# A two-layer graph network: in the first layer ACT fetches single rows with a register as offset, eight per group

**Profiler page.** The page is one execution under the profiler, slowest core; times in us unless marked ns, Lnnn a source line. Parts: engine busy times, 40 slices in busy tenths (PEclk is TensorE's granted clock), DMA queues, the critical chain, the costliest instruction groups (busy, mean ns, idle before and its releaser), DMA issues.

```text
span 4192.6 us, 46754 instructions
## 1 busy us (share of the span) xinstructions
PE 2828.2 (67%) x13152; PEld 2512.8 (60%) x13152; DVE 2274.2 (54%) x5592; ACT 880.3 (21%) x1962; POOL 3143.5 (75%) x3330
## 2 busy tenths in 40 slices
PE   3555555555555555555578878787778787878887
PEld 3444444444444444444467778687767777777776
DVE  6444444444444444444556666666566666666666
ACT  2222222222222222222311111111111111111111
POOL 7777777777777777777677777777777777777776
PEclk8766666766666666766666676767676767666667
DMA  4222222222222222222244555445545555555554
GB/s 111 46 46 46 52 46 46 46 52 46 45 46 51 46 46 46 46 52 46 46 129 133 134 137 134 134 132 134 136 134 134 134 136 134 134 134 136 134 133 111
DMA packets 290211, 383.69 MB, mean 92 GB/s; under 512 B 154078, under 2 KB 196735, under 8 KB 289951
## 3 DMA queue, kind: packets, MB, share of 16 engines
q0 software_dynamic: 132864, 251.83, 25.9%
q1 hardware_dynamic: 157087, 128.81, 10.3%
HBM read 360.62 MB, written 19.72 MB: 91 GB/s over the span
## 4 chain that ended last, share of the span: by engine, by line
POOL 57%; issue 28%; PE 12%; DVE 1%; DMA 1%; ACT 0%; DVEq 0%; POOLq 0%
POOL rows L444 57%; PE banks L529 10%; DMA rows<-in_x,src_i 1%; PE banks L507 1%; PE banks L490 0%; PE banks L482 0%; DVE xmax L818 0%; DMA rows<-key_value,src_i 0%; ACT banks L675 0%; PE banks L592 0%; ACT qkv L659 0%; PE banks L498 0%; DVE banks L841 0%; DVE onehot L808 0%; ACT ex L682 0%
## 5 line engine op out<-in xcount | busy, mean ns | idle before, releaser
L444 POOL DMA_INDIRECT rows<-key_value,src_i x1661 | 1571.1, 946 | 527.2 <-issue 505.4
L444 POOL DMA_INDIRECT rows<-in_x,src_i x1661 | 1570.9, 946 | 506.5 <-issue 491.6
L529 PE MATMUL banks<-ex,onehot 128*128 128x192 f32 x3322 | 1011.0, 473 | 873.3 <-issue 868.8
L529 PEld LDWEIGHTS banks<-ex,onehot 128*128 128x128 f32 x3322 | 844.6, 282 | 1029.1 <-issue 1018.0
L592 PE MATMUL banks<-onehot,vals 128*104 128x64 f32 x3322 | 562.9, 337 | 404.4 <-DVE vals L990 403.1
L592 PEld LDWEIGHTS banks<-onehot,vals 128*104 128x104 f32 x3322 | 515.1, 244 | 531.0 <-DVE vals L990 528.1
L921 DVE SCALAR_TENSOR_TENSOR ex<-banks,ex 128x384 f32<-128x384 f32 x416 | 230.3, 554 | 1056.7 <-ACT ex L682 1056.6
L561 PE MATMUL banks<-we_sb,ea 97*128 97x96 f32 x3322 | 621.3, 351 | 0.0
L561 PEld LDWEIGHTS banks<-we_sb,ea 97*128 97x128 f32 x3322 | 604.7, 272 | 0.0
L984 DVE TENSOR_TENSOR prod<-rows,banks 128x384 f32<-128x384 f32 x416 | 230.0, 553 | 636.1 <-DMA rows<-key_value,src_i 617.1
L572 PE MATMUL banks<-qw,onehot_t 128*128 128x192 f32 x1664 | 514.3, 451 | 2.7 <-DMA qw<-query 2.6
(11 more groups left out here) (106 smaller groups left out, 1452.0 us busy)
## 6 DMA issues: line engine op xcount, KB each, us to landing
ea<-in_edge_t SPq DMA_DIRECT2D x415, 192.0 KB
rows<-in_x,src_i POOLq DMA_INDIRECT x1661, 2.5
rows<-key_value,src_i POOLq DMA_INDIRECT x1661
qw<-query SPq DMA_DIRECT2D x832, 24.0 KB
key_value<-qkv SPq DMA_DIRECT2D x24, 400.0 KB, 3.1
x<-in_x SPq DMA_DIRECT2D x7, 672.0 KB, 7.6
query<-qkv SPq DMA_DIRECT2D x24, 192.0 KB, 3.5
out<-outs SPq DMA_DIRECT2D x24, 192.0 KB
```

Source lines behind the costliest of these rows:

```text
L444: pool.indirect_dma_start(out=to[0:n, r, u, :], out_offset=None, in_=table, in_offset=bass.IndirectOffsetOnAxis(ap=src_i[0:n, g * G + u:g ...
L529: last = nc.tensor.matmul(ps_sum0[b], onehot[:, r, u, :], ex[:, b, u, :], start=u == 0, stop=u == n - 1)
```

**Old kernel.**

- time, median of 3 runs: 4195.11 us
- the profiled execution: its time: 4194.33 us
- its span in the profile: 4192.6 us
- POOL busy: 3143.5 us (75%)
- PE busy: 2828.2 us (67%)
- DVE busy: 2274.2 us (54%)
- ACT busy: 880.3 us (21%)
- chain that ended last: POOL rows L444: 57%
- the same chain: issue: 28%
- gathers of the first layer, x1661: 1570.9 us busy, 506.5 us idle before
- gathers of the second layer, x1661: 1571.1 us busy, 527.2 us idle before

**Computes.**

```python
# layer 0, a softmax over the edges of each node and feature
m = relu(feat[src]) + 1e-7
ex = exp(m - seg_max[dst])
msg = segment_sum(ex / segment_sum(ex, dst)[dst] * m, dst)
x = layernorm(x + (feat + msg) @ W + b)
# layer 1, eight heads of 12
score = exp(clip((K[src] * Q[dst] / sqrt(12) * (edge_attr @ We + be)).sum(-1), -5, 5))
h = segment_sum(V[src] * score, dst) / (segment_sum(score, dst) + 1e-6)
x = layernorm(x + h)
```

**Modification.** In every 16th group, from group 25 on (25 groups in all), POOL gathers three tiles and not four. The rows of the fourth tile are fetched by ACT into a buffer of its own (`single`, two of them), eight rows in each of the 16 groups before the one ahead of it: two loads of four registers with node numbers, and eight transfers of one row (384 bytes), each with a register as offset. Their node numbers are loaded ahead by SyncE, one small transfer per tile. ACT takes the RELU of such a group in two instructions.

```diff
--- before.py
+++ after.py
@@ -46,6 +46,10 @@
 HV = HD + 1
 W1 = HEADS * HV
 KV = D + W1
+ROWS = 8
+ROW_STEP = P // ROWS
+ROW_FIRST = R0 + 1 + ROW_STEP
+ROW_TILES = max(0, (NG - 2 - ROW_FIRST) // ROW_STEP + 1)
 TINY = 1e-37
 LIMIT = 64.0
 EPS_MSG, EPS_LN, EPS_Z, CLIP = 1e-7, 1e-5, 1e-6, 5.0
@@ -71,6 +75,16 @@
 
 def stage(c, name):
     return last_group(c) + (WIDE if c < NC - 2 else NEAR)[name]
+
+
+def row_tile(g):
+    if g < ROW_FIRST or (g - ROW_FIRST) % ROW_STEP or (g - ROW_FIRST) // ROW_STEP >= ROW_TILES:
+        return None
+    return (g - ROW_FIRST) // ROW_STEP
+
+
+def gathered(g):
+    return G - 1 if row_tile(g) is not None else tiles_of_group(g)
 
 
 def build(nc, x, src_pt, dst_pt, first, ids, edge_t, w0, wqkv, we, out):
@@ -96,6 +110,8 @@
         sums1 = sb("sums1", [W1, SW])
         rows = sb("rows", [P, R1, G, KV])
         src_i = sb("src_i", [P, NG * G], I32)
+        single = sb("single", [P, 2, D])
+        single_i = sb("single_i", [1, ROW_TILES + 1, P], I32)
         rel = sb("rel", [P, NG, G])
         lane = sb("lane", [P, NG, G])
         base = sb("base", [P, NG], I32)
@@ -185,6 +201,8 @@
         s_wi = sem("s_wi")
 
         s_row = [sem(f"s_row{r}") for r in range(R0)]
+        s_single_i = sem("s_single_i")
+        s_single = [sem(f"s_single{b}") for b in range(2)]
         s_relu = sem("s_relu")
         s_exp = sem("s_exp")
         s_p = sem("s_p")
@@ -366,6 +384,9 @@
                         sp.dma_start(qw[half * WIN:(half + 1) * WIN, r, half * D:(half + 1) * D],
                                      query[bass.ds(node, WIN), :]).then_inc(s_qw[r], 16)
 
+                for i in range(ROW_TILES):
+                    t = (ROW_FIRST + i * ROW_STEP) * G + G - 1
+                    sp.dma_start(single_i[0:1, i, :], ids[t:t + 1, 0:P]).then_inc(s_single_i, 16)
                 for g in range(RE):
                     load_edges(g)
                 for c in range(NC):
@@ -438,8 +459,8 @@
             pool.iota(done_to[:, :], pattern=[[CN, NG // PER + 2], [0, PER]], base=-CN,
                       channel_multiplier=0).then_inc(s_const, 1)
 
-            def gather(g, r, to, table, s):
-                for u in range(tiles_of_group(g)):
+            def gather(g, r, n_tiles, to, table, s):
+                for u in range(n_tiles):
                     n = TAIL_ROWS if g * G + u == ET - 1 else P
                     pool.indirect_dma_start(
                         out=to[0:n, r, u, :], out_offset=None, in_=table,
@@ -448,18 +469,18 @@
 
             pool.wait_ge(s_src[0], 16)
             for g in range(R0):
-                gather(g, g, xr, x, s_row[g])
+                gather(g, g, gathered(g), xr, x, s_row[g])
             pool.wait_ge(s_src[1], 16)
             with pool.If(1 - irregular(pool, POOL_ENGINE)):
                 for g in range(R0, NG):
                     pool.wait_ge(s_sum, min(g - PACE, 2 * (g - R0)) + 1)
-                    gather(g, g % R0, xr, x, s_row[g % R0])
+                    gather(g, g % R0, gathered(g), xr, x, s_row[g % R0])
                 for b in range(2):
                     pool.wait_ge(s_kvw[b], 16 * ((NC + 1 - b) // 2))
                 for g in range(NG):
                     if g >= PACE:
                         pool.wait_ge(s_sum1, g - PACE + 1)
-                    gather(g, g % R1, rows, key_value, s_row1[g % R1])
+                    gather(g, g % R1, tiles_of_group(g), rows, key_value, s_row1[g % R1])
                 pool.nop(nofuse=True)
 
         @block.tensor
@@ -668,11 +689,29 @@
 
             with act.If(1 - irregular(act, ACT_ENGINE)):
                 def relu_rows(g):
-                    b, r, n = g % 2, g % R0, tiles_of_group(g)
-                    act.wait_ge(s_row[r], 16 * G * (g // R0) + 16 * n)
+                    b, r, n, i = g % 2, g % R0, gathered(g), row_tile(g)
+                    act.wait_ge(s_row[r], 16 * sum(gathered(k) for k in range(r, g + 1, R0)))
                     if g >= 2:
                         act.wait_ge(s_p, g - 1)
-                    nc.scalar.activation(ps_relu[b][:, 0:n, :], xr[:, r, 0:n, :], ACT.Relu).then_inc(s_relu, 1)
+                    last = nc.scalar.activation(ps_relu[b][:, 0:n, :], xr[:, r, 0:n, :], ACT.Relu)
+                    if i is not None:
+                        act.wait_ge(s_single[i % 2], 16 * P * (i // 2 + 1))
+                        last = nc.scalar.activation(ps_relu[b][:, n, :], single[:, i % 2, :], ACT.Relu)
+                    last.then_inc(s_relu, 1)
+
+                def fetch_rows(g):
+                    i, lo = (g - R0) // ROW_STEP, (g - R0) % ROW_STEP * ROWS
+                    if g < R0 or i >= ROW_TILES:
+                        return
+                    if lo == 0 and i >= 2:
+                        act.wait_ge(s_relu, ROW_FIRST + (i - 2) * ROW_STEP + 1)
+                    for k in range(0, ROWS, 4):
+                        nodes = nc.values_load_multi_w_load_instructions(
+                            single_i[0:1, i, lo + k:lo + k + 4], engines=[ACT_ENGINE], min_val=0, max_val=NT * P - 1,
+                            skip_runtime_bounds_check_because="ids are node numbers")[1]
+                        for j in range(4):
+                            nc.scalar.dma_start(single[lo + k + j:lo + k + j + 1, i % 2, :],
+                                                x[bass.ds(nodes[j], 1), :]).then_inc(s_single[i % 2], 16)
 
                 def exp_rows(g):
                     b, n = g % 2, tiles_of_group(g)
@@ -694,9 +733,11 @@
                             copy_projected(c, tiles_of_chunk(c) - (c == NC - 1))
 
                 act.wait_ge(s_gneg, 1)
+                act.wait_ge(s_single_i, 16 * ROW_TILES)
                 for g in range(NG):
                     relu_rows(g)
                     exp_rows(g)
+                    fetch_rows(g)
                     node_stages(g - 2)
                 for at in range(NG - 2, NG + 9):
                     node_stages(at)
```

**Estimate beforehand.** The prediction took ACT to become the first layer's bottleneck at 5.4 to 5.5 us per group against POOL's 4.99; 400 groups x 0.5 us add 200 us, giving 4,400 us, with a range from 4,162 to 4,620 us.

**Effect.** Change in run time: +5.4%.

The changed kernel takes 4419.5 us (median of 8 runs, 4417.5 to 4421.03), the kernel before 4194.89 us in the same comparison. The ratio is 1.0535, 95% interval 1.0524 to 1.0547: slower by 224.6 us. The profiled execution took 4418.61 us, its span is 4416.8 us.

What follows compares the result with a forecast made beforehand.

Steps and rivals of the forecast that it cites:

- The mechanism: First layer: ACT's register loads and row transfers make it the bottleneck, POOL waits for the sums; slower, chance 0.65.
- POOL sets the pace before, at 1.25 us per gather, and 25 gathers are worth 31 us.: First layer: POOL never rests, about 4.99 us per group of four; 25 fewer gathers give 31 us if POOL still paces.
- These gathers are worth nothing once ACT is the bottleneck.: First layer: with ACT above POOL's 4.99 us per group, POOL waits for the sums and its fewer gathers gain nothing.
- ACT needs 5.4 to 5.5 us per group.: ACT in 400 first-layer groups: RELU 0.49, node stages 0.30, transfers 4.0 and register loads 0.6 us.
- The rounding up: ACT's excess over POOL's 4.99 us per group, taken as 0.5 us: 400 groups, 200 us more.
- Eight transfers cost 4.0 us, 0.5 us each.: ACT's single-row fetches per group: placed between 4.5 us and 3.0 us for eight at SyncE's prices.
- two prices of SyncE: SyncE's transfers: 0.56 us each with a register offset, 0.32 us for one without.
- Two register loads cost 0.3 us each, an estimate that no row bore out.: ACT's two loads of four registers per group: estimated at 0.3 us each, 0.6 us together.
- The fetching can run on beside the EXP.: ACT per group: transfers overlap the EXP, leaving them about 4.2 us of POOL's 4.99 after RELU and node stages.
- Were a transfer to cost about 0.42 us or less, all would fit.: Rival case for ACT's transfers: they fit its idle time, POOL stays bottleneck, 4,166 us; chance of faster 0.32.
- At 0.56 us each it would be about 4,590 us.: Case where each ACT single-row transfer costs SyncE's register-offset price of 0.56 us: kernel about 4,590 us.
- The wait for the node numbers at the start is nearly hidden.: Start: ACT's first RELU waits for 25 more small loads; eight groups POOL fetches ahead hide nearly all of it.

**Why the prediction was right.**

It forecast 4,400 us, slower with a chance of 0.65; measured were 4419.5 us. **The main cause of the outcome: ACT spends 4.57 us of each group on two register loads (1.13 us) and on issuing eight transfers (3.44 us), and so needs 5.55 us per group, against 4.99 us of POOL. POOL waits for it, and in the 400 groups with fetching the first layer runs at ACT's pace: 400 x 0.56 = 224 us.** With the same transfers issued by SyncE the kernel took 31.0 us less than the kernel before (4170.89 against 4201.88 us), so neither the traffic nor the gathers taken from POOL were at fault. The mechanism was forecast rightly; that the forecast fell on its side of the threshold, and so near the measured time, was in part luck, as two terms were off in opposite directions.

Point by point:

- *POOL sets the pace before, at 1.25 us per gather, and 25 gathers are worth 31 us.* Right: measured 31.0 us (23 to 37), as soon as ACT is left alone.
- *These gathers are worth nothing once ACT is the bottleneck.* Right: with POOL gathering all tiles again and ACT fetching as well, the kernel was 5.31% slower than before, against 5.35%.
- *ACT needs 5.4 to 5.5 us per group.* Near in the sum; the parts were off and made up for each other. The node stages of a chunk recur every 94.3 us in the mean (190.35 to 2264.40 us in 22 steps), 17 groups, so 5.55 us per group, of which 5.16 us are the plain cycle and 0.39 us the node stages (predicted 0.30). The terms of the prediction add up to 0.49 + 0.30 + 4.0 + 0.6 = 5.39 us, 0.40 us above POOL's pace, which over 400 groups gives 4,355 us; it reckoned with 0.5 us. The rounding up brought it nearer to 4419.5 us, and nothing stood behind it.
- *Eight transfers cost 4.0 us, 0.5 us each.* Too much by 0.56 us. They take 3.44 us: 0.37 us from one to the next, and 0.61 us for the first after each load. The price of 0.5 us was a middle between two prices of SyncE for larger transfers; the lower of them gave 0.37 us.
- *Two register loads cost 0.3 us each, an estimate that no row bore out.* This is the term that was mis-sized the other way: the first takes 0.52 us of the cycle and the second 0.61 us, with their gaps, 1.13 us and not 0.6 us. It decided the direction: with the transfers at the measured 3.44 us and the loads at 0.6 us the sum would have been 4.83 us, under POOL's 4.99, and the forecast would have been faster.
- *The fetching can run on beside the EXP.* Right: the first load starts with the EXP, and the transfers follow the load and not the end of the EXP. With one load of eight registers in place of two of four, the first transfer began 0.88 us behind the start of the EXP and not 0.65 us, by just the 0.23 us that the load is longer (721 ns against 490 ns). Beside one EXP of the changed kernel that ran from 1207.29 to 1207.87 us, transfers went out from 1207.63 us on.
- *Were a transfer to cost about 0.42 us or less, all would fit.* Too generous, as it rests on the loads' 0.6 us. By the prediction's own terms the limit was (4.2 - 0.6) / 8 = 0.45 us, and the transfers' mean is 3.44 / 8 = 0.43 us: that limit was kept, and yet the sum is over POOL's pace by 5.55 - 4.99 = 0.56 us per group, because of the loads and the node stages.
- *At 0.56 us each it would be about 4,590 us.* The terms give 5.87 us per group and 4,547 us; the rest is again a rounding up. No run had this price.
- *The wait for the node numbers at the start is nearly hidden.* Too good: the 25 small loads take SyncE 7.32 us, ACT's first RELU starts at 46.81 us (37.60 before), and POOL waits 5.76 us at its ninth group, where it had its gap of 0.30 us. Where POOL sets the pace, that takes about 5.5 us of the 31 us.

The cycle of 5.16 us can be read from the chain of waits of the changed kernel (start, duration, what):

```profile
1187.90 0.50 ACT banks L696
1188.40 0.02 issue
1188.42 0.49 ACT ex L721
1188.91 0.03 issue
1188.94 0.04 ACTq L713
1188.98 0.03 issue
1189.01 0.03 ACTq L713
1189.04 0.03 issue
1189.07 0.45 ACTq L713
...
1189.54 0.04 ACTq L713
...
1189.61 0.03 ACTq L713
...
1189.67 0.21 ACTq L713
...
1190.04 0.21 ACTq L713
...
1190.41 0.21 ACTq L713
...
1190.66 0.58 ACTq L709
```

A transfer is three instructions of L713 in a row: one on registers (0.04 us), a move (0.03 us) and the transfer (0.21 us, but 0.45 us for the first behind a load), with 0.03 us between each two. L709 is the second load of four registers; the first runs under the EXP's piece at 1188.42. The cycle is thus 0.53 us from RELU to EXP, 0.52 and 0.61 us for the loads, twice 0.61 + 3 x 0.37 = 1.72 us for the transfers, and 0.06 us up to the next RELU: 5.16 us. The Trainium skill, "DMA: Bandwidth & Descriptors", Latency and other measured facts, puts the floor of a register load at about 600 ns and says that the compiler unrolls by four by default to spread it. The trace shows less: 330 ns at the least and 490 ns in the median for four registers. It agrees that a good part of the cost is fixed, as eight registers took 721 ns in the median and not twice 490; on a straight line through the two medians about 260 ns would be fixed, an estimate. With one load of eight per group the kernel was 200 us faster than with two of four.

**What to carry to other kernels.**

An engine that looks idle isn't free to issue transfers: count its stream of instructions, here 0.37 us per single-row transfer with a register offset and 0.5 to 0.6 us per load of four registers, against the idle time per round, and add to the mean what comes in bunches: with one load of eight registers per group ACT took 4.54 us per plain group, or about 4.93 us in the mean with the 0.39 us of node stages (an estimate), under the pace of 4.99 us, and still held POOL up by about 52 us, nearly all of it in one wait of 1.8 to 3.7 us per chunk. If the work is worth doing, give it to an engine that has nothing else to do in that stage; on SyncE the same fetches made the kernel 0.7% faster. Past the pace of the bottleneck each tenth of a microsecond per round comes back times the number of rounds, 40 us here.

**What the runs showed of the hardware.**

- A transfer of one row of 384 bytes holds the issuing engine's queue for 213 ns on ACT (225 ns on SyncE), against 510 ns for a transfer of 64 rows with a register offset and 320 ns for one of 96 partitions without. The register arithmetic around it adds 0.16 us with the gaps, so one comes every 0.37 us.
- On ACT the first such transfer behind a register load takes 0.45 us and not 0.21 us; on SyncE two that were behind a load took 0.30 and 0.26 us and not 0.225 us, and none of its 3,200 took longer than 304 ns. The cause stays open.
- A load of eight registers takes 721 ns in the median, one of four 490 ns, both on ACT: four more registers add 231 ns, so about half of a load of four is a fixed cost (an estimate).
- The 3,200 small transfers did not change POOL's gather, whoever issued them: 944 ns in the median in the kernel before, in the changed one and with SyncE fetching.
